# Routing cut into single interleaved steps, the second layer's input normalised after the gather, and filler matmuls on TensorE

## What was changed

Five things change. (1) The routing of a chunk and the row and expert tables are cut into single VectorE instructions, each a part of its own with a place in the order, with a wait on the step that it needs; parts of other work stand between them. Some are reordered (the class ends are copied from PSUM first, the early tables take fewer steps, the late rows come in four batches with a semaphore step each). (2) ScalarE no longer makes x1 before the scatter: the scattered row holds the raw sum z, the token's weights, and two more words, the scale and the shift of the layer norm; after a block is loaded or gathered, one ScalarE instruction per block makes x1 in place, ahead of the transposition. The ring of 40 tiles is gone: rows go from a 64-tile buffer. The row grows from 138 to 140 words. (3) TensorE multiplies a constant matrix of ones by itself, 128x512 bf16, 20 times before its first real work and 26 times at places in the order; nobody reads the results. ScalarE runs one gelu on a constant at its beginning. (4) For groups 1 to 15 the gate a is made by ScalarE in place of VectorE (`DECAY_ACT`). (5) The late evaluations use four PSUM banks for the up products in place of three. All of the table of ticks is new.

```diff
-EARLY_CHUNKS = 3
-EARLY_TILES = FIRST_TILE[EARLY_CHUNKS]
-EARLY = max(EARLY_TILES - (CLASSES - 1), 0)
+STAGES = ((3, FIRST_TILE[3] - (CLASSES - 1)),)
...
-ROW = TOKEN_AT + 1
+SCALE_AT = TOKEN_AT + 1
+SHIFT_AT = TOKEN_AT + 2
+ROW = TOKEN_AT + 3
...
-DECAY_ACT = ()
+DECAY_ACT = tuple(range(1,16))
...
-ROW_RING = 40
+ROW_RING = TILES
...
-H_RING = 3
+H_RING = 4
-LATE_H = ("h0", "h1", "h2")
-LATE_TURNS = ("x", "p")
+LATE_H = ("h0", "h1", "h2", "p")
+LATE_TURNS = ("x", "q")
+WARM_UP = 20
...
+    "warm": (
+        140, 227, 326, 335, 344, 364, 494, 532, 1497, 1506, 1515, 1524, 1545, 1904, 1913, 1922, 2045, 2054, 2165,
+        2174, 2183, 2270, 2279, 2288, 2369, 2427
...
             def scatter(i):
...
-                    gp_once.wait_ge(pool_step, steps[0])
                     gp_once.wait_ge(slots_ready, k + 1)
                     gp_once.wait_ge(weights_ready, k + 1)
-                if i % TPG == 0:
-                    gp_once.wait_ge(x1_ready, i // TPG + 1)
+                gp_once.wait_ge(z_ready, 2 * (i // TPG + 1))
+                gp_once.wait_ge(ln_ready, batch_of(LN_BATCHES, i // TPG) + 1)
                 gp.indirect_dma_start(sorted_rows, bass.IndirectOffsetOnAxis(ap=slot_i[:, i:i + 1], axis=0),
-                                      x1_row[:].bitcast(I32)[:, i % ROW_RING, :], None).then_inc(scattered[k], 16)
+                                      rows_i[:, i, :], None).then_inc(scattered[k], 16)
...
                 if n >= GATHER_RING:
-                    gp_once.wait_ge(rows_turned, b - GATHER_RING + 1)
+                    gp_once.wait_ge(x1_ready, b - GATHER_RING + 1)
...
+            def warm(_):
+                nc.tensor.matmul(banks["u"][:].rearrange("p (i c) -> p i c", c=P), ones[:], for_each(ones[:], 4), start=True,
+                                 stop=True)
+
+            pe_once.wait_ge(ones_ready, 1)
+            for _ in range(WARM_UP):
+                warm(_)
             pe_once.wait_ge(ident_ready, 1)
...
             act_once.wait_ge(half_ready, 1)
+            nc.scalar.activation(gelu_of_half[:], half[:], ACT.Gelu).then_inc(gelu_loaded, 1)
...
-            def x1(g):
-                act_once.wait_ge(ln_ready, batch_of(LN_BATCHES, g) + 1)
...
-                for j in range(TPG):
-                    i = g * TPG + j
-                    last = nc.scalar.activation(x1_row[:, i % ROW_RING, 0:D], z[:, i, :], ACT.Identity,
-                                                bias=shift[:, i:i + 1], scale=rstd[:, i:i + 1])
-                last.then_inc(x1_ready, 1)
+            def x1(b):
+                if b < EARLY:
+                    act_once.wait_ge(early_loaded[b % LOAD_RING], 16 * (b // LOAD_RING + 1))
+                else:
+                    n = b - EARLY
+                    act_once.wait_ge(xr_ready[n % GATHER_RING], 16 * (n // GATHER_RING + 1))
+                nc.scalar.activation(xr[:, b, 0:D], xr[:, b, 0:D], ACT.Identity, bias=xr[:, b, SHIFT_AT:SHIFT_AT + 1],
+                                     scale=xr[:, b, SCALE_AT:SCALE_AT + 1]).then_inc(x1_ready, 1)
...
-            def late_rows(_):
-                dve_once.wait_ge(rows_known, 1)
-                for first in range(FIRST_GATHERS, LATE, TABLE_STEP):
-                    ins = rows_of(first, min(TABLE_STEP, LATE - first))
-                    if first + TABLE_STEP < LATE:
-                        link(ins)
-                ins.then_inc(rows_known, 1)
+            def r_gone(q):
+                at, n = table_blocks(q)
+                after("l_ends", 0)
+                if q:
+                    after("r_sum", q - 1)
+                step("r_gone", q, nc.vector.tensor_tensor(ended[:, 0:n, :], over(place_no[:, at:at + n], CLASSES),
+                                                          for_each(ends[:], n), ALU.is_ge))
+
+            def r_steps(q):
+                n = table_blocks(q)[1]
+                dve_once.wait_ge(dve_step, max(done["r_gone", q], done["l_jump", 0]))
+                step("r_steps", q, nc.vector.tensor_tensor(ended[:, 0:n, :], ended[:, 0:n, :], for_each(jump[:], n), ALU.mult))
```

More of the change, by code:

```diff
@@ L34 @@
 MAX_TILES = TPG * max(CHUNK_GROUPS)
-EARLY_CHUNKS = 3
-EARLY_TILES = FIRST_TILE[EARLY_CHUNKS]
-EARLY = max(EARLY_TILES - (CLASSES - 1), 0)
+STAGES = ((3, FIRST_TILE[3] - (CLASSES - 1)),)
+STAGE_FIRST = [0] + [blocks for _, blocks in STAGES]
+EARLY_CHUNKS = STAGES[-1][0]
+EARLY = STAGES[-1][1]
+MOST_EARLY = max(b - a for a, b in zip(STAGE_FIRST, STAGE_FIRST[1:]))
+EARLY_WORDS = [sum((2 * (b - a) + 3) // 4 * 4 for a, b in zip(STAGE_FIRST[:s], STAGE_FIRST[1:])) for s in range(len(STAGES) + 1)]
 LATE = TILES - EARLY
@@ new lines @@
+    "copy_weights": (
+        779, 808, 1008, 1180, 1435, 1522, 1555, 1590, 1671, 1798, 1831, 1882
+    ),
+    "scatter": (
[4 rows of a table added]
+    ),
+    "class_experts": (
+        461,
+    ),
+    "read_logits": (
+        352, 870, 1310, 1914, 2428
+    ),
+    "sum_logits": (
+        485, 1062, 1539, 2162, 2433
+    ),
+    "top_1": (
+        504, 1069, 1545, 2178, 2439
+    ),
+    "tie_1": (
+        522, 1076, 1561, 2205, 2444
+    ),
+    "key_1": (
+        541, 1087, 1577, 2212, 2449
+    ),
+    "pick_1": (
+        555, 1094, 1605, 2219, 2455
+    ),
@@ new lines @@
+    "first": (
+        570, 1100, 1612, 2226, 2460
+    ),
+    "gap": (
+        588, 1115, 1632, 2237, 2468
+    ),
+    "exp_shift": (
+        617, 1197, 1731, 2352, 2740
+    ),
+    "exps": (
+        622, 1204, 1740, 2359, 2752
+    ),
+    "others": (
+        585, 1111, 1628, 2233, 2466
+    ),
+    "top_2": (
+        590, 1119, 1636, 2241, 2471
+    ),
+    "tie_2": (
+        619, 1136, 1647, 2252, 2477
+    ),
+    "key_2": (
+        634, 1152, 1654, 2258, 2482
+    ),
+    "pick_2": (
+        649, 1179, 1661, 2265, 2487
+    ),
@@ new lines @@
+    "both_key": (
+        661, 1195, 1667, 2272, 2493
+    ),
+    "hot": (
+        665, 1201, 1673, 2289, 2497
+    ),
+    "second": (
+        663, 1212, 1669, 2274, 2494
+    ),
+    "mark_second": (
+        671, 1223, 1684, 2284, 2503
+    ),
+    "sum_exps": (
+        658, 1246, 1774, 2394, 2791
+    ),
+    "exp_inv": (
+        674, 1254, 1781, 2404, 2796
+    ),
+    "weigh": (
+        677, 1250, 1798, 2400, 2794
+    ),
+    "rank": (
+        681, 1221, 1693, 2302, 2506
+    ),
@@ new lines @@
+    "class_end": (
+        717, 1281, 1759, 2362, 2541
+    ),
+    "hot_slots": (
+        732, 1285, 1763, 2366, 2545
+    ),
+    "sum_slots": (
+        761, 1299, 1783, 2384, 2562
+    ),
+    "slots": (
+        779, 1314, 1796, 2399, 2571
+    ),
+    "weights": (
+        695, 1258, 1809, 2409, 2809
+    ),
+    "e_count": (
+        1778,
+    ),
+    "e_full": (
+        1793,
+    ),
+    "e_avail": (
+        1813,
+    ),
+    "e_end": (
+        1831,
+    ),
+    "e_jump": (
+        1817,
+    ),
@@ new lines @@
+    "e_gone": (
+        1836,
+    ),
+    "e_steps": (
+        1852,
+    ),
+    "e_sum": (
+        1863,
+    ),
+    "e_place": (
+        1879,
+    ),
+    "early_rows": (
+        1883,
+    ),
+    "e_first": (
+        1887,
+    ),
+    "e_second": (
+        1885,
+    ),
+    "e_pe": (
+        1893,
+    ),
+    "early_tables": (
+        1891,
+    ),
+    "e_start": (
+        1845,
+    ),
+    "e_room": (
+        1850,
+    ),
+    "e_used": (
+        1861,
+    ),
+    "taken": (
+        1888,
+    ),
@@ new lines @@
+    "late_place": (
+        1897,
+    ),
+    "d_taken": (
+        1895,
+    ),
+    "late_jump": (
+        1900,
+    ),
+    "l_count": (
+        2551,
+    ),
+    "l_rest": (
+        2568,
+    ),
+    "l_ends": (
+        2575,
+    ),
+    "l_starts": (
+        2607,
+    ),
+    "l_jump": (
+        2573,
+    ),
+    "r_gone": (
+        2580, 2688, 2869, 2949
+    ),
+    "r_steps": (
+        2609, 2719, 2894, 2980
+    ),
+    "r_sum": (
+        2630, 2798, 2913, 3002
+    ),
@@ new lines @@
+    "rows": (
+        2957, 3010, 3012, 3029
+    ),
+    "p_some": (
+        2577,
+    ),
+    "p_after": (
+        2605,
+    ),
+    "p_meets": (
+        2636,
+    ),
+    "p_expert": (
+        2640,
+    ),
+    "p_present": (
+        2666,
+    ),
+    "find_present": (
+        2686,
+    ),
+    "late_prefix": (
+        2693,
+    ),
+    "n_before": (
+        2718,
+    ),
+    "n_eval": (
+        2730,
+    ),
+    "number_evals": (
+        2749,
+    ),
+    "late_table": (
+        2775,
+    ),
@@ L177 @@
+    "eval_tables": (
+        2821,
+    ),
+    "gather": (
[3 rows of a table added]
     ),
     "x1": (
[L179 to L187, removed]
[4 rows of a table removed]
[L192 to L198, removed]
@@ L223 @@
[L223 to L255, removed]
@@ L385, with stage_of @@
               "tanh_a", "tanh_r", "gelu", "decay", "input_1", "input_2", "scan", "mix", "copy_logits", "residual",
-              "squares", "x1_root", "x1", "turn_weights", "copy_weights", "scatter", "class_experts",
```

(102 more changed lines are left out.)

685 lines of the change are left out of this document (388 added, 297 removed), and 184 rows, old and new, of the table TIMETABLE.

## The program it belongs to

```python
# L0_attn_x: (8, 1024, 128) f32: 8 sequences, 8192 tokens
def _L0_attn_ref(x, w_norm, W_in, lambda_log, W_out):
    x_norm = _rmsnorm(x, w_norm)
    gate_a, gate_r, v = jnp.split(jnp.einsum('btd,de->bte', x_norm, W_in), 3, axis=-1)
    a, r, v = sigmoid(gate_a), sigmoid(gate_r), gelu(v, approximate=False)
    u = (1.0 - a) * (r * v) * sigmoid(lambda_log)
    # h = a_t * h + u_t along the 1024 places of each sequence; y holds every h
    return x + jnp.einsum('bte,ed->btd', y, W_out)

def _L0_ffn_ref(hidden_states, w1, w2, router_w):   # 8 experts, the best 2 of each token
    probs = softmax(x @ router_w.T)
    topk_w, sel = jax.lax.top_k(probs, 2)
    combine = (one_hot(sel, 8) * topk_w[..., None]).sum(axis=1)
    h = jnp.einsum('td,eid->tei', x, w1)             # 2 * 256 columns per expert
    y = h[..., 256:] * silu(h[..., :256])
    return jnp.einsum('tei,ehi,te->th', y, w2, combine)

x = _layernorm(x + _L0_attn_ref(x, ...))
x = _layernorm(x + _L0_ffn_ref(x, ...))
```

## Where the time went without the edit

| | before |
|---|---|
| time, median of 3 (range) | 394.15 us (393.48 to 395.74) |
| the profiled execution's own time, its span | 394.78 us, 392.7 us |
| mean granted TensorE clock | 0.955 |
| busy: TensorE, VectorE, ScalarE, GpSimd | 338.0, 284.8, 262.3, 249.7 us |
| instructions on TensorE | 2488 |

### Its profile

One profiled execution on the slowest core, in us unless ns is written; L12 is line 12 of the kernel. 1 busy time (PEld: TensorE's weight loads), 2 busy tenths in 40 slices (PEclk: granted clock), 3 DMA queues, 4 the chain that ended last, 5 costly groups with the idle time before them and its releaser, 6 DMA issues.

```text
span 392.7 us, 8603 instructions
## 1 busy us (share of the span) xinstructions
PE 338.0 (86%) x2488; PEld 292.7 (75%) x2488; DVE 284.8 (73%) x906; ACT 262.3 (67%) x692; POOL 249.7 (64%) x379
## 2 busy tenths in 40 slices
PE   0877997999498688859999999999999999999950
PEld 0364665666264287649899999999999999999940
DVE  4588897997967777896755455676868686777870
ACT  1428887888868779934667767776676676666610
POOL 6607789278887838775877777774616253362772
PEclk9988999999889989998999999999999999999995
DMA  7990010011101022211121212110000001010110
GB/s 206 293 278 2 15 43 1 2 45 38 37 29 59 30 65 66 74 53 43 48 58 56 58 55 57 45 58 29 33 22 29 29 22 36 7 49 3 55 40 13
DMA packets 18764, 21.40 MB, mean 54 GB/s; under 512 B 3688, under 2 KB 14832, under 8 KB 18720
## 3 DMA queue, kind: packets, MB, share of 16 engines
q0 software_dynamic: 5728, 12.33, 9.9%
q1 hardware_dynamic: 12992, 8.53, 8.2%
HBM read 12.13 MB, written 8.72 MB: 53 GB/s over the span
## 4 chain that ended last, share of the span: by engine, by line
PE 55%; POOL 20%; DVE 9%; issue 7%; ACT 4%; DMA 1%; SPq 1%; POOLq 0%; DVEq 0%; ACTq 0%
PE ps_h L1099 32%; POOL sorted_rows L902 11%; PE ps_u L1108 10%; PE ps_t L1108 6%; POOL out L929 3%; POOL rstd L876 2%; ACT x_row L1194 2%; PE ps_p L971 1%; DVE xr L1647 1%; PE ps_h L971 1%; PE ps_t L962 1%; DMA x_in<-in_L_attn_x 1%; PE ps_q L1010 1%; PE ps_x L984 1%; POOL rms_inv L854 1%
## 5 line engine op out<-in xcount | busy, mean ns | idle before, releaser
L1099 PE MATMUL ps_h<-x_in,w_up 128*128 (+1 forms) x1240 | 167.0, 278 | 0.6 <-issue 0.3
L1099 PEld LDWEIGHTS ps_h<-x_in,w_up 128*128 128x128 f32 x1240 | 153.1, 194 | 1.9 <-issue 0.9
L1238 ACT COPY w_up<-w_t 128x512 f32 x155 | 95.3, 616 | 32.7 <-PE ps_h L1099 31.4
L902 POOL DMA_INDIRECT sorted_rows<-x_row,slot_i x64 | 69.0, 1078 | 32.1 <-issue 18.2
L1248 ACT ACTIVATE silu<-ps_h 128x256 f32<-128x256 f32 x155 | 59.3, 383 | 40.0 <-PE ps_h L1099 40.0
L929 POOL DMA_INDIRECT out<-fin,xr x64 | 63.0, 984 | 25.1 <-issue 13.9
L1620 DVE TENSOR_TENSOR y<-silu,ps_h 128x256 f32<-128x256 f32 x155 | 63.8, 416 | 12.8 <-ACT silu L1248 8.6
L1108 PE MATMUL ps_u<-w_t,y 128*128 x368 | 58.7, 282 | 6.7 <-DVE xr L1647 6.5
L1647 DVE SCALAR_TENSOR_TENSOR xr<-ps_u,xr 128x128 f32 (+1 forms) x92 | 32.3, 351 | 40.0 <-PE ps_u L1108 35.3
L916 POOL DMA_INDIRECT xr<-sorted_rows,row_i x51 | 48.8, 956 | 17.8 <-issue 15.2
L1108 PEld LDWEIGHTS ps_u<-w_t,y 128*128 128x128 f32 x368 | 49.1, 194 | 9.1 <-issue 8.7
(11 more groups left out here) (213 smaller groups left out, 486.7 us busy)
## 6 DMA issues: line engine op xcount, KB each, us to landing
x_in<-in_L_attn_x SPq DMA_DIRECT2D x16, 256.0 KB, 5.3
xr<-in_L_ffn_w SPq DMA_DIRECT2D x1, 1024.0 KB, 14.0
sorted_rows<-x_row,slot_i POOLq DMA_INDIRECT x64, 2.4
out<-fin,xr POOLq DMA_INDIRECT x64, 2.2
xr<-sorted_rows SPq DMA_DIRECT2D x13, 69.0 KB, 1.8
xr<-sorted_rows,row_i POOLq DMA_INDIRECT x51, 2.5
w_in_raw<-in_L_attn_W_in SPq DMA_DIRECT2D x1, 192.0 KB, 2.7
w_out_raw<-in_L_attn_W_out SPq DMA_DIRECT2D x1, 64.0 KB
```

What stands on the lines that cost most here:

```text
L902: gp.indirect_dma_start(sorted_rows, bass.IndirectOffsetOnAxis(ap=slot_i[:, i:i + 1], axis=0), x1_row[:].bitcast(I32)[:, i % ROW_RING, :], ...
L1099: last = nc.tensor.matmul(to[:, j * P:(j + 1) * P], w_up[:, m % H_RING, j * P:(j + 1) * P], xt_flat[:, bass.ds(at, D)], start=True, stop=True)
L1238: nc.scalar.copy(w_up[:, m % H_RING, :], w_t[:, bass.ds(at, 2 * INTER)]).then_inc(w_up_ready, 1)
```

## On the chip

Run time went down by 4.0%.

| | after |
|---|---|
| time, median of 4 (range) | 378.87 us (378.26 to 380.06) |
| kernel before beside it, median of 4 | 394.94 us (393.48 to 395.83) |
| ratio, 95% interval | 0.960 (0.956 to 0.964) |
| span of the profiled execution | 376.4 us (before: 392.7 us) |
| mean granted TensorE clock | 0.969 |

The change takes 4.0% off, 16 us. Times are medians of all executions of a kernel; an execution that took over 1.5% more than the fastest of its kernel counts in the median but not in the ratio. The kernel before was timed beside every kernel of this study and took 394.9 to 396.6 us there, so kernels are compared "by the ratios": the difference of their ratios to it, times 395 us.

A forecast was written before the change was run, and what follows sets the result against it. From about 180 us on TensorE sets the time and those 200 us stay; the gain comes from the first 180 us, where engines wait for one another: 394 - 4 - 5 - 9 = 376 us, range 366 to 389.

The forecast's parts named there:

- the waits behind VectorE's tables: Before 180 us: VectorE's late tables, made in one block, delay additions TensorE needs; single steps give back about 4 us.
- the clock: First 180 us: about 17 us at the lower level; filler matmuls avoid most, half of what is lost becomes time, 5 us.
- the feared case: Saturated part: ScalarE's fixed order makes TensorE wait 0.1 us in each of 155 evaluations; 402 us, slower with chance 0.06.
- x1 off the way to the scatter: Chain into the scatters: x_row, 25.6 us of ScalarE, is taken off it; late evaluations start about 9 us earlier.

## Looking back

### Why the prediction was right, and where its terms were wrong

The prediction was 376 us, in a range of 366 to 389; the measured time is 378.87 us. Forecast and size hold. The sum of three terms, 4 + 5 + 9 = 18 us, came close to the measured 16 us, but the terms were mis-sized in both directions: the waits behind VectorE's tables were worth about 10 us and not 4, the clock and x1 together, all that came before the first evaluation, about 5 us and not 14. That the errors cancel is luck. The direction is not luck: the waits, the lower clock and the hold-up by x1 were all found, and the saturated part stayed as it was.

**What bounds the kernel.** The prediction said that TensorE sets the time from about 180 us on and that the change removes nothing there. That is shown by every kernel measured: from the first late evaluation (the first that the tables made last have to name) to the end it is 195.4 to 195.6 us, whether the kernel takes 379 or 410 us. TensorE was busy for 40.00 us of 40 in both versions between 320 and 360 us. The feared loss there, by x1 on ScalarE, didn't come, although the prediction had looked at an easy stretch (ScalarE 27.25 us of 40): between 200 and 240 us it is busy for 37.5 us of 40. Its price for the feared case (0.1 us in each of 155 evaluations and the early gain lost), 402 us, doesn't follow from its terms either; 394 + 15 is 409. The fourth PSUM bank gave nothing there where x1 stands ahead of the scatter: 195.4 us with three banks, 195.5 with four. Whether it helps with x1 behind the gather wasn't tried.

**The main cause: VectorE's uninterrupted runs, predicted at 4 us.** The routing tables, made by VectorE in uninterrupted runs of small instructions, kept TensorE waiting, mostly for the additions that stood behind them. The stretch from the first evaluation to the first late one fell from 55.0 to 42.8 us, 12.2 of the 16.3 us that the span lost. Of these, 8.3 us are TensorE's idle time, which fell from 8.5 to 0.2 us; about 2 us more are clock, and about 2 are matmuls that only moved to another stretch. With all routing steps of the changed kernel put back into uninterrupted runs, and nothing else, the stretch took 54.2 us and the kernel 390.23 us, 10 us more by the ratios (0.985 against 0.960); in the trace 8.4 us of idle time and 3.0 us of lower clock came back, for the same 344 matmuls. With three of the four batches of late row tables in one run, and nothing else, it took 51.0 us (the kernel 387.18 us, 5 us more by the ratios, with 4 us to either side): that run of 5.8 us holds up an addition for which TensorE idles for 5.3 us, and then the matmuls run for 5.7 us at the lower of the two clock levels (eight up matmuls in 1.9 us and not in 1.06), worth 2.9 us. The prediction took the idle time alone, from the longest single wait, and left out both the clock behind it and the shorter waits around it (in the kernel before, 8.5 us of idle time between 142 and 200 us in eight waits, 6.5 us of it for additions, and the longest wait 4.7). Behind the 4.7 us wait of the kernel before, one group of four down matmuls and one of eight up matmuls ran at the lower level, about 1.4 us lost. Cutting the same block in three in the kernel before brought only 1.8 us in this stretch (ratio 0.990, 0.982 to 0.999): 1.4 us of clock and 0.4 us of waiting, since VectorE still worked through blocks of 1.7 to 2.1 us. What removed the wait was single steps with evaluation work between them.

That the addition stands behind the tables though its data is ready is the order of the instruction stream: with the late rows in one run its four matmuls were done at 160.4 us, and VectorE ran it behind the last row step and one product. The Trainium skill, "PSUM — Partial Sum Buffer", section "Engine vs sequencer instructions", states it as a rule: the queues of ScalarE, VectorE and GpSimd are strict FIFO. The traces here agree, with the addition at 166.08 us behind a run that ended at 165.83.

**The clock, predicted at 5 us.** The kernel without the 46 fillers took 381.53 us (0.963, 0.956 to 0.970, against 0.960, 0.956 to 0.964). That is 1 us by the ratios, 3.7 us by the two profiled spans, with the first evaluation 2.5 us later. The direction is as forecast, though the ratios alone don't show it; the size was too large. The prediction took 17 us at the lower level, had the fillers avoid most of it, and turned half of what is lost into time. Its own figures give 4 us, since 17 us at half speed lose 8.5. Two steps were off. The fillers avoided less than half of it: up to the first evaluation about 10 us at the lower level remained of 17 (18 without the fillers); some 5 us more were avoided at the start, where matmuls ran at half speed without them. And of the time so regained, some 6 us by estimate (half of 8 and half of 5), only 2.5 us showed in the first evaluation. That the rest went into TensorE's waits for VectorE and ScalarE there is argued, not isolated by a run.

**x1 off the way to the scatter, predicted at 9 us.** The prediction saw the scatters wait for slots and weights, with ScalarE's x1 behind, and expected the late evaluations 9 us earlier from moving it. That x1 can hold them up is shown: with x1 made ahead of the scatter again, the first evaluation of the changed kernel started at 154.5 us in place of 138.0, and the kernel took 394.87 us, 14 us more by the ratios. But as a share of the gain the term was too large. In the measured change all that came before the first evaluation, by x1, by the fillers, by the gate and by the new order, is 4.3 us, about 5 with the eight matmuls that moved there. The new order is fitted to the new placing: with x1, gate, fillers and runs all put back in it the kernel took 410.10 us, 3.5% more than the kernel before. So 14 us is what x1 costs in this order, at the places it was given there, not what moving it gave: ScalarE then waited 7.0 us, in the first 140, for GpSimd's scale and shift, against 4.0 us in the kernel before. With the gate back on VectorE too, x1 ahead of the scatter delayed the first evaluation by 12.7 us in place of 16.5.

**Left open.** What moving x1 alone would bring in the old order wasn't tried, so its own part in the 4.3 us isn't known, nor is that of the reordering of the first layer. The gate on ScalarE, the fourth bank and the early gelu were never undone alone. The runs of the last chunk's routing and of the other tables, apart from those three batches, account for the rest of the stretch (54.2 - 51.0 = 3.2 us, three shorter waits); which of them isn't known. Each stretch is read from one execution, and differences of 1 to 3 us between such readings mustn't be built on: the executions of the kernel before alone span 391.8 to 397.5 us. With the late rows glued, the ratios give 5 us (4 to either side) where the spans give 9.

### What to carry to other kernels

Look for the point after which nothing differs between versions (here the first late evaluation), and count gains only up to it. Count the instructions in a stretch too, since work can move across its ends. On an engine that works in order and also feeds a saturated one, a table computation should be cut into single instructions with the feeding work between them; here a block cut in three left most of the wait (4.45 of 4.72 us). A price measured by undoing one part in an order fitted without it isn't the part's share of the gain: here four parts undone cost 30 us where the whole change gave 16.

### What the runs showed of the hardware

A pause of TensorE costs more than its length. After idling for 5.26 us, eight 128x128 f32 matmuls took 1.92 and 1.91 us, the third eight 1.06 us again; in the kernel before, the pause of 4.72 us was followed by four down matmuls in 1.22 us in place of 0.71. The granted clock shows it as 0.80 and 0.86 in the two slices of 10 us around the longer pause. From the end of that pause to the end of the two slow groups it is 0.50, the lower level (1.2 GHz) throughout:

```profile
166.67:172.37 5.70, 5.70 (x26) 5.70 (x27) 1.92 (x7) 1.68 (x4) 1.95 (x3) 0.50 0.11 38
```

The Trainium skill, "TensorE: Matmul & The Clock Gate", section "HAM oscillation — how this bites in real kernels", puts the penalty at half of the time spent throttled. The trace agrees: about 5.7 us at the lower level, and a stretch that grew by 2.9 us beyond the idle time. With no pause above 1.8 us in that place, in the kernel before with its rows split, the clock of the same slice stayed at 1.00 although TensorE was busy for only 5.55 us of 10.
